# Three expert blocks a turn, a half-array pass in the scan, and a softmax shared with ScalarE

## What was changed

For L0 the blocks in a turn go from 4 to 3, and the turns of a group from 3 to 4; L2 and L3 keep 4. Bank indices take the half (s) into account, since 3 is odd. At the start of L0's loop the loads of the third block wait until the gather of the second has landed. In the scan the fifth term, whose input has values in one half of the rows and zeros in the other, becomes a 64-row matmul for each half of the columns, on different halves of the array. In L2's routing two units of the shared expert move to a later place. In the third attention's first two batches ScalarE takes the subtraction of the row's maximum (as a bias of the exponential) and the multiplication by the inverse sum (as a scale), in one instruction for each 36 columns.

```diff
-    "L0": dict(..., group=3, between=(2, 0, 2, 2), by_tile=(0,)),
-    "L2": dict(..., group=5, between=(6, 0, 2, 2), by_tile=(0, 2)),
+    "L0": dict(..., step=3, group=4, between=(2, 0, 2, 2), by_tile=(0,)),
+    "L2": dict(..., step=4, group=5, between=(4, 0, 2, 4), by_tile=(0, 2)),
+    "L3": dict(..., step=4, group=4),
...
     def exponentials(g):
         act.wait_ge(lowered, g + 1)
+        if g < early:
+            for i in range(CH * g, CH * g + CH):
+                ins = act.activation(sc[:, i, :], sc[:, i, :], ACT.Exp, bias=mx[:, i:i + 1])
...
+    def scale(g):
+        if g < early:
+            act.wait_ge(inverted, g + 1)
+            for i in range(CH * g, CH * g + CH):
+                ins = act.activation(sc[:, i, :], sc[:, i, :], ACT.Copy, scale=total[:, i:i + 1])
+            ins.then_inc(act_probs, 1)
...
+            if g < early:
+                dve.sem_inc(lowered, 1)
+            else:
+                dve.tensor_tensor(part, part, spread(top, 2, SEQ), ALU.subtract).then_inc(lowered, 1)
...
+            if g < early:
+                dve.reciprocal(tot, tot).then_inc(inverted, 1)
+                return
...
     def project(t, a, made):
-        terms = ((w_high, 0, x_high), (w_high, 0, x_low), (w_low, 0, x_high), (w_high, 1, x_mixed), (w_low, 1, x_top))
+        terms = ((w_high, 0, x_high), (w_high, 0, x_low), (w_low, 0, x_high), (w_high, 1, x_mixed))
...
+        for s in range(2):
+            at = 256 + 128 * a
+            mm = pe.matmul(T.bank[2 * a + s][:, 0:HALF], w_low[t % NW][half_of(s), at:at + 128],
+                           x_top[half_of(s), HALF * s:HALF * s + HALF], start=False, stop=True)
         mm.then_inc(made, 1)
...
-        for j in range(STEP):
+        for j in range(X.step):
+            if key == "L0" and j == 2:
+                sp.wait_ge(X.gathered[1], 16)
             X.load(sp, j, j)
...
-                fetch(2)
-                put(1)
-                fetch(3)
-                put(2)
-                put(3)
+                for j in range(2, STEP):
+                    fetch(j)
+                    put(j - 1)
+                put(STEP - 1)
```

More of the change, by code:

```diff
@@ L39 @@
 BRIDGE = 2
-STEP = 4
 ZEROS = 6
@@ L49 @@
 MOE = {
-    "L0": dict(experts=16, top=2, pairs=2, cap=TOKENS, width=384, chunks=3, group=3, between=(2, 0, 2, 2), by_tile=(0,)),
-    "L2": dict(experts=128, top=6, pairs=6, cap=192, width=464, chunks=4, group=5, between=(6, 0, 2, 2), by_tile=(0, 2)),
-    "L3": dict(experts=16, top=3, pairs=3, cap=TOKENS, width=384, chunks=3, group=4),
+    "L0": dict(experts=16, top=2, pairs=2, cap=TOKENS, width=384, chunks=3, step=3, group=4, between=(2, 0, 2, 2), by_tile=(0,)),
+    "L2": dict(experts=128, top=6, pairs=6, cap=192, width=464, chunks=4, step=4, group=5, between=(4, 0, 2, 4), by_tile=(0, 2)),
+    "L3": dict(experts=16, top=3, pairs=3, cap=TOKENS, width=384, chunks=3, step=4, group=4),
 }
 for _m in MOE.values():
-    _steps = -(-((TOKENS * _m["pairs"] + _m["experts"] * (R - 1)) // R) // STEP)
+    _steps = -(-((TOKENS * _m["pairs"] + _m["experts"] * (R - 1)) // R) // _m["step"])
     _m["groups"] = -(-_steps // (SETS * _m["group"]))
-    _m["blocks"] = STEP * (SETS * _m["group"] * _m["groups"] + 1)
+    _m["blocks"] = _m["step"] * (SETS * _m["group"] * _m["groups"] + 1)
 MAX_BLOCKS = max(_m["blocks"] for _m in MOE.values())
@@ L567, in head_attention @@
     pt = sb("pt", [128, IMAGES, 2, H3, SEQ]) if space is None else space[1]
+    early = BATCHES - 2 if sparse else 0
+    inverted, act_probs = sem("inverted"), sem("act_probs")
     scored, sc_in, lowered, exps, probs, turned, cleared, pt_in, pv, att_in, step = map(
@@ L603, in turn @@
         def turn(g):
-            pe.wait_ge(probs, g + 1)
+            if g < early:
+                pe.wait_ge(act_probs, g + 1)
+            else:
+                pe.wait_ge(probs, g + 1 - early)
             if g == 0:
@@ L659, in exponentials @@
             act.wait_ge(lowered, g + 1)
-            part = sc[:, CH * g:CH * g + CH, :]
-            act.activation(part, part, ACT.Exp).then_inc(exps, 1)
+            if g < early:
+                for i in range(CH * g, CH * g + CH):
+                    ins = act.activation(sc[:, i, :], sc[:, i, :], ACT.Exp, bias=mx[:, i:i + 1])
+            else:
+                part = sc[:, CH * g:CH * g + CH, :]
+                ins = act.activation(part, part, ACT.Exp)
+            ins.then_inc(exps, 1)
+        def scale(g):
[4 more added lines that the diff above has]
+                ins.then_inc(act_probs, 1)
         def take_turned(g):
+            scale(g)
             for i in range(0, PER, 2):
@@ L720, in lower @@
                 link(ins)
-                link(dve.tensor_copy(top, top8[:, CH * g:CH * g + CH, 0]))
+                if g < early:
+                    link(dve.tensor_scalar(top, top8[:, CH * g:CH * g + CH, 0], -1.0, None, ALU.mult))
+                else:
+                    link(dve.tensor_copy(top, top8[:, CH * g:CH * g + CH, 0]))
                 link(dve.tensor_tensor(kept[:, CH * g:CH * g + CH, :], part,
@@ L726, in lower @@
                 link(dve.tensor_reduce(top, part, AX.X, ALU.max))
-            dve.tensor_tensor(part, part, spread(top, 2, SEQ), ALU.subtract).then_inc(lowered, 1)
+            if g < early:
+                dve.sem_inc(lowered, 1)
+            else:
+                dve.tensor_tensor(part, part, spread(top, 2, SEQ), ALU.subtract).then_inc(lowered, 1)
         def normalize(g):
@@ L1292, in project @@
                         at = 256 * k + 128 * a
-                        mm = pe.matmul(T.bank[2 * a + s][:, 0:HALF], w[t % NW][:, at:at + 128],
-                                       x[:, HALF * s:HALF * s + HALF], start=(n == 0), stop=(n == len(terms) - 1))
+                        pe.matmul(T.bank[2 * a + s][:, 0:HALF], w[t % NW][:, at:at + 128],
+                                  x[:, HALF * s:HALF * s + HALF], start=(n == 0), stop=False)
+                for s in range(2):
+                    at = 256 + 128 * a
+                    mm = pe.matmul(T.bank[2 * a + s][:, 0:HALF], w_low[t % NW][half_of(s), at:at + 128],
+                                   x_top[half_of(s), HALF * s:HALF * s + HALF], start=False, stop=True)
                 mm.then_inc(made, 1)
@@ L1393, in _ @@
         def _(dve):
-            dve.tensor_copy(x_top[64:128, :], T.zero[64:128, 0:TOKENS]).then_inc(x_split, 1)
             dve.reciprocal(inv_a[:, :], p["sA"]).then_inc(inverted, 1)
@@ L1399, in _ @@
             dve.tensor_copy(x_mixed[:, :], xs[:, 1, :]).then_inc(x_split, 1)
-            dve.wait_ge(x_split, 3)
+            dve.wait_ge(x_split, 2)
             dve.tensor_tensor(x_low[:, :], xs[:, 0, :], x_high[:, :], ALU.subtract).then_inc(x_split, 1)
-            dve.tensor_copy(x_top[0:64, :], x_mixed[0:64, :])
+            dve.tensor_copy(x_top[:, :], x_mixed[:, :]).then_inc(x_split, 1)
+            dve.wait_ge(x_split, 4)
             dve.tensor_tensor(x_mixed[64:128, :], xs[64:128, 1, :], x_mixed[64:128, :], ALU.subtract).then_inc(x_split, 1)
@@ L1448, in __init__ @@
         self.N = self.I // self.C
+        self.step = STEP = m["step"]
         self.w1_d, self.w2_d = T.dram[f"{key}w1"], T.dram[f"{key}w2"]
@@ L1475, in gather @@
     def gather(self, pool, j):
-        at = self.rows_in[j // STEP][:, j % STEP:j % STEP + 1]
+        at = self.rows_in[j // self.step][:, j % self.step:j % self.step + 1]
         pool.indirect_dma_start(self.xr[j][:, :], None, self.x_rows[:, :], bass.IndirectOffsetOnAxis(ap=at, axis=0))\
@@ L1770, in experts @@
         if key == "L3":
-            X.xt = [X.sb(f"xtb{j}", [128, 2, R]) for j in range(STEP)]
-            X.centred = [X.sb(f"centred{j}", [X.N, X.C, DIM + 1]) for j in range(STEP)]
+            X.xt = [X.sb(f"xtb{j}", [128, 2, R]) for j in range(X.step)]
+            X.centred = [X.sb(f"centred{j}", [X.N, X.C, DIM + 1]) for j in range(X.step)]
         with ExitStack() as of_route:
@@ L1969, in _ @@
         pool.wait_ge(table_known, 1)
-        pool.tensor_copy(X.rows_in[0][:, :], X.idx[:, 0:STEP, 0]).then_inc(X.idx_in, 1)
+        pool.tensor_copy(X.rows_in[0][:, :], X.idx[:, 0:X.step, 0]).then_inc(X.idx_in, 1)
         pool.wait_ge(X.idx_in, 1)
@@ L2100, in run_blocks @@
     B, I, C, N, E, group = X.B, X.I, X.C, X.N, X.E, X.group
+    STEP = X.step
     BUFS = SETS * STEP
@@ L2209, in upwards @@
                     pe.wait_ge(X.loaded[s + j], r * 32 + 32)
-                    banks = (gate_bank[j % 2], up_bank[j % 2])
+                    banks = (gate_bank[(s + j) % 2], up_bank[(s + j) % 2])
                     for a in range(2):
@@ L2229, in downwards @@
                     for f in range(C):
-                        mm = pe.matmul(down_bank[j % 2][0:R, 0:DIM], act_out[j][:, f, :], wd[:, f, :], start=(f == 0), stop=(f == C - 1))
+                        mm = pe.matmul(down_bank[(s + j) % 2][0:R, 0:DIM], act_out[j][:, f, :], wd[:, f, :], start=(f == 0), stop=(f == C - 1))
```

(20 more changed lines are left out.)

## The computation

```python
# L0 ffn: 16 experts, each token uses 2, width 384
shared = silu(x @ swg) * (x @ swu) @ swd
for e in range(E):
    routed = routed + comb[:, e:e+1] * (silu(x @ wg[e]) * (x @ wu[e]) @ wd[e])

# L2 attn: the scan; B_sel and C_sel are projections of x, one for each channel and state
h = a_t * h + bx_t
y_t = sum(h * c_t, axis=-1)

# L3 attn: softmax over the 40% largest scores
kth = top_k(attn_weights, top_k)[0][..., -1:]
attn = softmax(where(attn_weights >= kth, attn_weights, min_val))
```

## The kernel as it stood

| what | value |
|---|---|
| time, median of 3 runs (range) | 917.07 us (916.01 to 917.59) |
| the profiled execution's own time, and its span | 916.22 us, 914.4 us |
| busy: TensorE, VectorE, ScalarE, GpSimd | 90%, 43%, 33%, 32% |
| L0 weight loads of 576 KB (page, DMA issues) | 12 + 12 |
| scan: start of one projection pass of 288 columns to the next (timeline at 380 us) | 0.13 us |
| first-layer loop: first TensorE instruction, last | 84.00 us, 159.78 us |

### Its profile

One profiled execution on the slowest core, in us unless ns is written; L12 is line 12 of the kernel. 1 busy time (PEld: TensorE's weight loads), 2 busy tenths in 40 slices (PEclk: granted clock), 3 DMA queues, 4 the chain that ended last, 5 costly groups with the idle time before them and its releaser, 6 DMA issues. The chain is left out here.

```text
span 914.4 us, 18420 instructions
## 1 busy us (share of the span) xinstructions
PE 825.5 (90%) x6257; PEld 672.8 (74%) x6257; DVE 397.7 (43%) x1186; ACT 303.4 (33%) x634; POOL 289.6 (32%) x320
## 2 busy tenths in 40 slices
PE   8995999899989989999889999999999868898991
PEld 5774999565676569996558999999565656698991
DVE  2343222333451478784752222222153965444443
ACT  2430222325462276762301222222334133334340
POOL 0003455200002156760123444444110000257762
PEclk9987999997899989998879999999999877889995
DMA  9715899300000332200336899999841302469885
GB/s 361 275 28 192 290 307 300 115 1 1 1 2 1 127 119 79 73 12 1 135 132 214 291 308 315 313 311 302 249 126 46 114 2 56 154 213 259 276 257 153
DMA packets 56443, 148.84 MB, mean 163 GB/s; under 512 B 7952, under 2 KB 18944, under 8 KB 55872
## 3 DMA queue, kind: packets, MB, share of 16 engines
q1 hardware_dynamic: 47296, 125.10, 40.3%
q0 software_dynamic: 9088, 22.98, 9.5%
HBM read 134.58 MB, written 13.47 MB: 162 GB/s over the span
## 5 line engine op out<-in xcount | busy, mean ns | idle before, releaser
L1478 POOL DMA_INDIRECT L_xr<-x_rows_L,L_rows_in x92 | 93.0, 1011 | 40.3 <-issue 20.0
L2281 DVE TENSOR_TENSOR L_act<-L_hid,bank 116x512 f32<-116x512 f32 (+1 forms) x56 | 35.8, 640 | 153.5 <-ACT L_hid L2250 153.5
L2170 POOL DMA_INDIRECT y_rows_L<-L_yb,L_rows_out x56 | 55.7, 995 | 99.5 <-ACT L_yb L2256 90.4
L2250 ACT ACTIVATE L_hid<-bank 116x512 f32<-116x512 f32 (+1 forms) x56 | 31.3, 559 | 158.7 <-PE bank L2220 158.7
L2214 PE MATMUL bank<-L_xtb,L_w 128*116 128x128 f32 (+1 forms) x464 | 57.5, 277 | 0.0
L2214 PEld LDWEIGHTS bank<-L_xtb,L_w 128*116 128x116 f32 (+1 forms) x464 | 55.0, 187 | 0.0
L2230 PE MATMUL bank<-L_w,L_act 116*128 116x192 f32 (+1 forms) x232 | 45.8, 338 | 0.0
L1544 POOL TENSOR_TENSOR L_s_up<-L_s_hid,L_s_up 116x288 f32<-116x288 f32 (+1 forms) x10 | 8.2, 818 | 114.3 <-ACT L_s_up L1538 114.3
L1378 POOL TENSOR_TENSOR ssm_w_low<-ssm_wbc,ssm_w_high 128x512 fp32r<-128x512 f32 x24 | 31.1, 1300 | 38.1 <-ACT ssm_w_high L1333 38.1
L2214 PE MATMUL bank<-L_xtb,L_more 128*116 128x128 f32 (+1 forms) x352 | 42.6, 273 | 0.0
L2256 ACT ACTIVATE L_yb<-bank,L_xr 128x192 f32<-128x192 f32 x56 | 23.6, 421 | 54.9 <-PE bank L2230 44.6
(11 more groups left out here) (460 smaller groups left out, 1867.6 us busy)
## 6 DMA issues: line engine op xcount, KB each, us to landing
L_w<-in_L2w SPq DMA_DIRECT2D x20, 696.0 KB, 5.7
L_more<-in_L2w SPq DMA_DIRECT2D x20, 696.0 KB, 5.8
L_w<-in_L2w SPq DMA_DIRECT2D x20, 384.0 KB, 6.7
L_more<-in_L2w SPq DMA_DIRECT2D x20, 384.0 KB, 7.4
L_w<-in_L0w SPq DMA_DIRECT2D x12, 576.0 KB, 5.4
L_more<-in_L0w SPq DMA_DIRECT2D x12, 576.0 KB, 4.5
ssm_wbc<-in_wBC SPq DMA_DIRECT2D x24, 256.0 KB, 2.7
L_w<-in_L3w SPq DMA_DIRECT2D x16, 384.0 KB, 3.9
```

Source lines behind the costliest of these rows:

```text
L1478: pool.indirect_dma_start(self.xr[j][:, :], None, self.x_rows[:, :], bass.IndirectOffsetOnAxis(ap=at, axis=0))\
L2170: pool.indirect_dma_start(X.y_rows[:, :], bass.IndirectOffsetOnAxis(ap=rows_out[h][:, j:j + 1], axis=0), y[s + j][:, :], None).then_inc(st ...
L2250: act.activation(hid[j][:, :, :], cols(gate_bank[j % 2][0:N, 0:C * R], C), ACT.Silu).then_inc(acted, 1)
L2281: dve.tensor_tensor(act_out[j][:, :, :], hid[j][:, :, :], cols(up_bank[j % 2][0:N, 0:C * R], C), ALU.mult)\
```

## Expected

Each stage was taken to have its own limit, TensorE in the scan and first layer's loop, VectorE in the third attention's softmax; gains of 5 + 3 + 1.5 + 0.5 + 0, about 10 us, gave 907 us, range 899 to 916.

## Timing with the edit

Slower: a run takes 0.55% more time than it did.

| | before | after |
|---|---|---|
| time, median of 7 runs (range) | 917.07 us (915.86 to 919.85) | 923.73 us (919.57 to 926.93) |
| ratio, 95% interval | | 1.0055 (1.0029 to 1.0081) |
| profiled execution, span | 916.22 us, 914.4 us | 926.93 us, 924.9 us |
| mean granted TensorE clock of that execution | 0.92 | 0.912 |

The account below looks back on a forecast made before the run.

Parts of the forecast that it names:

- the half-array pass in the scan: Scan's fifth term: pairs save about 0.2 to 0.26 us a tile, all of it showing, 5 us over 24 tiles.
- TensorE is the limit: Scan: VectorE starts a tile every 3.63 us and waits 0.53 us of that for TensorE's projections.
- the price of the pair: Scan: pairs priced from twelve half-array matmuls at 0.94 us against twelve full ones at 1.50 us.
- The first layer's loop: TensorE-bound loop: six turns of three blocks give 7.2 us less, but 6.5 to 9 us of stall eats it.
- 18 blocks or fewer: First layer's loop: six turns if true; otherwise seven turns, 15 us more, 922 us in all; slower given 0.09.
- The gather of a turn's third block: First layer's loop: 4.2 us of room, 6.0 us to land, so 1.3 to 1.8 us of stall in five turns.
- the earlier start: First layer's loop: held loads let the first gathers land early, 1.5 us gained.
- The softmax: Third attention: two passes of 0.76 us leave VectorE for each of two batches, 3 us; ScalarE's replacements run under VectorE.
- The moved units: Third layer's routing: moving two units of the shared expert is worth 0.5 us at most.
- the rest of the forecast: All outside the scan: softmax 3, early first gathers 1.5, moved units 0.5, first layer's loop 0 us.

## Afterwards

### Why the prediction was wrong

The forecast was 907 us, 10 us faster; measured were 923.7 us, 6.7 us slower.

**Main cause: the half-array pass in the scan costs half a microsecond a tile, where it was to save a quarter.** Each projection of the scan is a sum of five matmul terms; the change turned the fifth, a pass over all 128 rows for each half of the columns, into a pair of 64-row passes. With the pass over all rows put back and the rest of the change kept, the kernel took 905.5 us where the kernel before took 921.1 us on the same chip; with the half-array pass alone, 933.3 us. In the traces a tile of the scan goes from 3.63 to 4.13 us, and the 24 tiles from 86.0 to 97.3 us. That TensorE is the limit there was right: VectorE's wait for the projections grew from 0.53 to 0.84 us, so all of the loss shows. For the pair a gain of 5 us was forecast and a loss of 11.2 us came, 16 of the 16.7 us between the forecast and the measured time.

**The step that failed** is the price of the pair. It was taken from the expert loop, where twelve 64-row matmuls in a row took 0.94 us and twelve full ones 1.50 us, a ratio carried over to passes that stand in pairs. What the ratio hides is a cost at each change between 128-row and 64-row matmuls. The overlap itself is real: with both passes on the same half of the array a tile took 4.40 us, 0.27 us more. But with the two pairs of a tile put side by side, so that two changes stood where there had been four, a tile took 3.75 us: 0.19 us for each change. Four changes cost 0.76 us and two overlaps save 0.26 us, which is the 0.50 us. The Trainium skill, page "TensorEngine Tiling (Array Packing)", section "Tiling Modes", says that changing the tiling mode drains TensorE. The traces fit that with a cost of 0.19 us a change; what TensorE does in this time they don't show.

The expert loop of the kernel before already held the number. These are the last full matmul and the 64-row ones behind it; the row at 103.82, cut from the timeline a little later, is the ten behind the first pair:

```profile
103.40 0.28 PE L2214 MATMUL bank<-L_xtb,L_more 128*128 128x128 f32 x1
103.61 0.94 PE L2220 MATMUL bank<-L_xtb,L_more 64*128 64x128 f32 x12
```

```profile
103.82 0.72 PE L2220 MATMUL bank<-L_xtb,L_more 64*128 64x128 f32 x10
104.47 0.33 PE L2198 MATMUL bank<-par_const,L_xr 128*128 128x128 f32 x1
```

Full matmuls there start 0.11 us apart (eleven steps from 102.17 to 103.40). From the last of them to the first pair it is 0.21 us, and to the second pair 0.21 us again: about 0.19 us more than two steps of 0.11. So six overlapped pairs should take 0.67 us at that spacing and took 0.86 us (103.61 to 104.47). This is spread on twelve matmuls there, and falls on two in the scan.

**The first layer's loop: the mechanism right, the size a little over.** Six turns of three blocks replaced five of four, so 18 blocks or fewer were in use; that had been left open. The gather of a turn's third block came late in each of five turns, 5.8 us of waits in all where 6.5 to 9 us were forecast, since gathers landed in 5.0 us at the median rather than 6.0 us. In the three other profiles with this loop the five waits came to 4.1 to 5.9 us. With the earlier start (2.1 us against a forecast of 1.5 us) the loop ended 2.9 us earlier.

**The softmax: near in size, in part by luck.** 3 us were forecast, from VectorE's passes; from the first scores to the end of that attention the time fell from 46.9 to 43.1 us. VectorE's part of it, first maximum to last multiplication, fell by 2.0 us (41.5 to 39.4), and VectorE waited once for ScalarE, 0.68 us, which had not been forecast. The three other profiles with this softmax don't have that wait; there VectorE's part took 38.7 to 38.8 us, 2.7 to 2.8 us less than before. For each of the two batches the exponentials took ScalarE 3.5 us in sixteen small instructions (0.22 us each), and the scalings as much again; they lay under VectorE's work but for that wait. The other 1.7 us came behind VectorE's end, from TensorE: the transposes of the third batch had run at a granted clock of 0.50 (1.2 GHz), 3.20 us for 32, and held up those of the fourth. In the changed kernel they ran at 1.00 (2.4 GHz) and took 1.75 us.

**The moved units: wrong in size, by much.** They were given 0.5 us at most. Moved alone, they shortened their stage from 60.3 to 53.6 us, and the kernel by 0.4% (0.1 to 0.7%). Of the 6.6 us, 1.8 us lie ahead of the mask's sums, where 16 unit matmuls stand instead of 24, 1.7 us in the routing behind them, and 3.0 us in the stage's last 32 matmuls: 11.06 us in the kernel before at a granted clock of 0.73, and 8.03 us at 1.00, the full 2.4 GHz, with the new order. Those 32 took 8.03 us in all five profiles with the new order, and 11.06 and 9.87 us in the two with the old one. How the order brings the higher clock was not tested. In the four other profiles with the new order the whole stretch took 53.6 to 56.6 us, so not all of the gain comes every time.

**The clock ahead of the scan.** The changed kernel's profile lost another 9.8 us between the first layer's loop and the scan, in code that was not changed, at a granted clock of 0.86 instead of 0.93. With the full pass put back the same code took 2.4 us more than in the kernel before, at 0.91, so most of this loss doesn't come from that code by itself. The kernel with the half-array pass alone took 928.4 us in one execution, at a mean clock of 0.923, and 939.6 us in another, at 0.910. The seven runs of the changed kernel range from 919.6 us (0.922) to 926.9 us (0.912). Whether the half-array pass also lowers the clock elsewhere was not settled: with the full pass four runs had 0.923 to 0.928, with the half-array pass alone two of four had 0.913 or less, and putting the full pass back gave 18 us (measured on another chip) where the scan explains 11. The other 7 us stay open.

So it is chance that the rest of the forecast adds up. Beside the scan's 11.2 us the change gained 4.5 us in the medians, where 5 us had been forecast for these terms; with the full pass in the scan they gained 15.6 us.

### What to carry to other kernels

Half-array matmuls pay when they stand in long runs. Count the changes between 128-row and 64-row matmuls, at 0.19 us each here, against 0.13 us saved for each overlapped pair of 288 columns. By these two numbers, as an estimate, two changes need three pairs between them to break even, and more to gain.

A price read from a run of twelve holds for a run of twelve; before it is carried over, split it into what each instruction and what each run costs.

Where the depth of a loop's prefetch is cut, work out for each buffer the time from its issue to its use, and set it against the landing time of the trace: here that alone told 4.2 us of room against 5 to 6 us, and the waits came.

### What was not expected of the hardware

- A change between 128-row and 64-row matmuls took 0.19 us, into the 64-row ones and out of them, more than a whole pass of 288 columns (0.13 us).
- Four 64-row passes side by side, two on each half, took 0.46 us to the next instruction; a pair took 0.33 us. Two more passes cost 0.13 us, that of one full pass.
- Moving two small units of work in one stage changed the granted clock in its last 10 us from 0.73 to 1.00, which gave 3.0 us on 32 matmuls.
- The same 1020 matmuls took 126.8 us of TensorE time in one kernel's profile and 134.2 us in another's, at clocks of 0.92 and 0.87.
